# The first turns of a sparse-attention and mixture-of-experts layer: packed constants, keys ahead of queries, gate chains moved

## What was changed

- The constants: six tables that VectorE cast from float32 or scaled after they landed now come as bf16 packed in pairs inside the same array. The first transfer carries 772 float32 columns instead of 964; one table that only the gates use (`tie_at`) comes later in a transfer of its own.
- The biases of keys and values, spread by two broadcast transfers before, come as one row and are spread over the partitions by a product with a row of ones. `bo` and `x` by rows move behind the transfers that spread the queries.
- TensorE begins with eight products on zeros (128x512 bf16). The projection of keys and values of sequence 0 comes ahead of its queries; both products of sequence 1 move behind the first rough logits. The second candidates of sequence 0 are turned behind the rough logits of turn 1. The queries use `bank_o`, the keys `bank_m`.
- The weighting of the first two turns' probabilities moves from GpSimd to VectorE.
- The gates: for unit 0 the turning of `x1`, the gates' steps and the turning of gates each come one turn later and use the banks of the first sequences' projections, not `bank_m`. The choice of the top two is made with one subtraction and one comparison against `tie_at` in place of four operations of 128x256. For unit 1 the first steps run at `n == 3`, and the gates are turned at `n == 4` instead of 5.

The diff, cut to its core:

```diff
 def _(sp):
     sp.dma_start(xt_sb[:, 0, :], x_t[0]).then_inc(xt_in[0], 16)
-    sp.dma_start(wkvs_in_sb[:], w_kvs).then_inc(wkvs_in, 16)
-    sp.dma_start(table[:], consts).then_inc(table_in, 16)
+    sp.dma_start(table[:, 0:n_early], consts[:, 0:n_early]).then_inc(table_in, 16)
     sp.dma_start(xt_sb[:, 1, :], x_t[1]).then_inc(xt_in[1], 16)
-    for s in range(SEQS):
-        sp.dma_start(xn_sb[:, s], x[s].rearrange("(t p) c -> p t c", p=P)).then_inc(xn_in, 16)
...
-        sp.wait_ge(q_ready, s + 1)
+        sp.wait_ge(q_bf_ready, s + 1)
...
+    for s in range(SEQS):
+        sp.dma_start(xn_sb[:, s], x[s].rearrange("(t p) c -> p t c", p=P)).then_inc(xn_in, 16)
+    sp.dma_start(bo_sb[:], bo.to_broadcast([P, C])).then_inc(bo_in, 16)
     sp.dma_start(wo_sb[:], wo_t).then_inc(wo_in, 16)
+    sp.dma_start(table[:, n_early:], consts[:, n_early:]).then_inc(late_in, 16)
...
 def _(pe):
-    turn_bq()
-    pe.wait_ge(wq_ready, 1)
-    queries(0)
-    pe.wait_ge(wkvs_ready, 2)
-    for s in range(SEQS):
-        project(s, 1)
+    pe.wait_ge(still_zeroed, 1)
+    for _ in range(N_WARM):
+        mm(bank_a[0][:], still[:, 0:P], still[:])
+    turn_rows()
+    pe.wait_ge(wkvs_in, 16)
+    pe.wait_ge(wkvs_ready, 1)
+    project(0, 1)
+    pe.wait_ge(wq_ready, 1)
+    queries(0)
     pe.wait_ge(table_in, 16)
     turn(0, 1)
-    pe.wait_ge(tables_ready, 1)
     for i in range(TURNS + 2):
-        if 1 <= i and k1 + 2 <= NCAND:
+        if 2 <= i and k1 + 2 <= NCAND:
             turn(s1, k1 + 2)
         ... logits(i, i - 1)
+        if i == 1:
+            turn(0, 2)
         if i == 0:
+            project(1, 1)
             queries(1)
-        if i == 13:
-            gate_logits(0)
+            turn(1, 1)
...
-        if i == 14:
-            turn_gates(0)
-        if i == 0:
-            turn(1, 1)
         if i < TURNS and k + 2 <= NCAND:
             project(s, k + 2)
...
+        if i == 13:
+            turn_x1(0)
+        if i == 15:
+            turn_gates(0)
         if i >= 2:
             values(i - 2)
-        if i == 12:
-            turn_x1(0)
+        if i == 13:
+            gate_logits(0)
...
-        if n == 5:
+        if n == 4:
             turn_gates(1)

+    def turn_rows():
+        pe.wait_ge(one_set, 1)
+        pe.wait_ge(rows_in, 32)
+        mm(bank_b[1][:, 0:KVS], ones_row[:], rows_in_sb[:, C:C + KVS]).then_inc(bias_done, 1)
+        pe.wait_ge(bq_row_ready, 1)
+        mm(bank_b[0][:, 0:1], bq_row[:], ones_row[:, 0:1]).then_inc(bq_done, 1)

 def _(act):
-    act.dma_start(bias_k_in[:], b_kvs[:, 0:C].to_broadcast([P, C])).then_inc(bias_in, 16)
-    act.dma_start(bias_all[:, C:KVS], b_kvs[:, C:KVS].to_broadcast([P, KVS - C])).then_inc(bias_in, 16)
-    act.dma_start(bo_sb[:], bo.to_broadcast([P, C])).then_inc(bo_in, 16)
+    act.dma_start(rows_in_sb[:, C:C + KVS], b_kvs).then_inc(rows_in, 16)
+    act.dma_start(wk_in_sb[:], w_kvs[:, 0:C]).then_inc(wk_in, 16)
+    act.dma_start(wkvs_sb[:, C:KVS], w_kvs[:, C:KVS]).then_inc(wkvs_in, 16)
...
 def _(dve):
-    dve.wait_ge(table_in, 16)
-    dve.tensor_copy(ident_bf[:], ident)
-    ... (five more such)
...
-    def gates_softmax(u):
-        ... lsum, linv, score
-        gate_chain(u, dve.tensor_tensor(equal[:], other, own, ALU.is_equal), 5)
-        gate_chain(u, dve.tensor_tensor(ee, ee, tables["lower8"]..., ALU.mult), 6)
-    def gates_choose(u):
-        gate_chain(u, dve.tensor_tensor(better[:], other, own, ALU.is_gt), 7)
-        gate_chain(u, dve.tensor_tensor(better[:], better[:], equal[:], ALU.add), 8)
-        gate_chain(u, dve.tensor_reduce(rank8[:], better[:], AX_X, ALU.add), 9)
+    def gates_rank(u):
+        gate_chain(u, dve.tensor_tensor(ahead_by[:], other, own, ALU.subtract), 2)
+        gate_chain(u, dve.tensor_tensor(better, ahead_by, tables["tie_at"]..., ALU.is_gt), 3)
+        gate_chain(u, dve.tensor_reduce(rank8[:], better[:], AX_X, ALU.add), 4)
+    def gates_weigh(u):
+        ... lsum, linv, picked (rank8 < 1.5, times lexp), gate
...
+    candidates(0, 1)
+    dve.wait_ge(table_in, 16)
+    spread_bf(0)
+    ranks(0, 1)
+    dve.wait_ge(bq_ready, 1)
+    split_q(0)
     for i in range(TURNS + 2):
...
         if n == 3:
             gates_shift(1)
+            gates_rank(1)
         if n == 4:
-            gates_softmax(1)
-            gates_choose(1)
+            gates_weigh(1)
```

More of the change, by code:

```diff
@@ L62, with pairs_of_bf16 @@
 BIG = -MASKED
-CONST_PARTS = [("ident", P), ("before", P), ("seen", P), ("future", P), ("future0", P), ("minus_same", P),
-               ("slot", KEEP), ("times", QB), ("lower8", EXPERTS * EXPERTS), ("head", SLOTS)]
+CONST_PARTS = [("ident", P), ("before", P), ("slot", KEEP), ("times", QB), ("head", SLOTS)]
+BF16_PARTS = ["ident_bf", "negid_bf", "seen_bf", "future_bf", "minus_same_bf", "mask0"]
+LATE_PARTS = [("tie_at", EXPERTS * EXPERTS)]
+def pairs_of_bf16(a):
+    words = np.ascontiguousarray(a, np.float32).view(np.uint32)
+    return ((words + 0x8000) >> 16).astype(np.uint16).view(np.float32)
 def shape_constants():
@@ L74, in shape_constants @@
         "before": (r < c),
[L76 to L81, removed]
+        "ident_bf": (r == c),
+        "negid_bf": -1 * (r == c),
+        "seen_bf": (r < KEEP) | (r - KEEP <= c % QB),
+        "future_bf": KEEP * (c - KEEP > u),
+        "mask0": BIG * (c > u),
+        "minus_same_bf": -1 * (u == c % QB),
         "slot": np.broadcast_to(P - 1 - np.arange(KEEP), (P, KEEP)),
         "times": np.where(np.arange(QB)[None, :] == r, KEEP - np.arange(QB)[None, :], 1),
-        "lower8": np.broadcast_to(np.tril(np.ones((EXPERTS, EXPERTS)), -1).reshape(1, -1), (P, EXPERTS ** 2)),
+        "tie_at": np.broadcast_to(-1e-37 * np.tril(np.ones((EXPERTS, EXPERTS)), -1).reshape(1, -1), (P, EXPERTS ** 2)),
         "head": (r % SLOTS == np.arange(SLOTS)[None, :]),
     }
-    return np.concatenate([np.asarray(t[n], np.float32).reshape(P, w) for n, w in CONST_PARTS], axis=1)
+    early, late = ([np.asarray(t[n], np.float32).reshape(P, w) for n, w in parts] for parts in (CONST_PARTS, LATE_PARTS))
+    return np.concatenate(early + [pairs_of_bf16(t[n]) for n in BF16_PARTS] + late, axis=1)
 def post_ln_layer(nc, x, x_t, wq_t, bq, w_kvs, b_kvs, wo_t, bo, gate_t, w1, w3, w2, consts, out):
@@ L102, in sem @@
             return ctx.enter_context(nc.semaphore(name))
-        table = sb("table", [P, sum(w for _, w in CONST_PARTS)])
+        n_early = sum(w for _, w in CONST_PARTS) + len(BF16_PARTS) * P // 2
+        table = sb("table", [P, n_early + sum(w for _, w in LATE_PARTS)])
         at, tables = 0, {}
@@ L110, in post_ln_layer @@
         ident = tables["ident"]
[L111 to L117, removed]
+        for n in BF16_PARTS:
+            tables[n] = table[:, at:at + P // 2].bitcast(BF16)
+            at += P // 2
+        for n, w in LATE_PARTS:
+            tables[n] = table[:, at:at + w]
+            at += w
+        ident_bf, negid_bf, seen_bf = tables["ident_bf"], tables["negid_bf"], tables["seen_bf"]
+        future_bf, minus_same_bf, mask0 = tables["future_bf"], tables["minus_same_bf"], tables["mask0"]
+        still = sb("still", [P, 512], BF16)
+        ones_row = sb("ones_row", [1, P])
+        rows_in_sb = sb("rows_in_sb", [1, C + KVS])
         bq_row = sb("bq_row", [1, C])
@@ L270, in post_ln_layer @@
         BY_POOL = (6,)
+        N_WARM = 8
         def wait(eng, s, count):
@@ L310, in mask_of, with turned_bank, logit_bank @@
         def mask_of(s, k):
-            return mask0[:] if k == 0 else mask[:, s, k - 1, :]
+            return mask0 if k == 0 else mask[:, s, k - 1, :]
+        def turned_bank(u):
+            return bank_kv[0] if u == 0 else bank_m
+        def logit_bank(u):
+            return bank_kv[1] if u == 0 else bank_m
         def banks_of(n):
@@ L377, in spread_lo @@
                 shape = [P, FIRST, SLOTS, QB]
+                pool.wait_ge(q_lo_done, s + 1)
                 pool.tensor_tensor(
@@ L383, in chosen @@
                 pool.wait_ge(beats_ready, nth(s, c))
-                wait(pool, kv_done, nth(s, c) - 1 if c > 1 else s)
+                wait(pool, kv_done, nth(s, c) + 1 if nth(s, c) > 1 else 0)
                 pool.tensor_scalar(perm[:], tables["slot"], wins[:], None, ALU.is_equal).then_inc(perm_ready, 1)
@@ L440, in _ @@
             pool.wait_ge(table_in, 16)
[L441 to L446, removed]
             for i in range(TURNS + 2):
@@ L450, in _ @@
                     chosen(s, k + 1)
-                if i == 1:
-                    begin(1)
+                if i in (0, 1):
+                    spread_values(i, 1)
+                    spread_lo(i)
                 if 1 <= i and turn_of(i - 1)[1] + 2 <= NCAND:
                     spread_values(turn_of(i - 1)[0], turn_of(i - 1)[1] + 2)
-                if i in (1, 2):
-                    weigh(i - 1)
                 if i == 12:
@@ L490, in use_bank_m @@
                 m_read[:] = reader, count_after
-            def turn_bq():
-                pe.wait_ge(bq_row_ready, 2)
```

(123 more changed lines are left out.)

81 lines of the change are left out of this document (33 added, 48 removed).

## The program it belongs to

```python
q, k, v = heads(x @ Wq.T + bq), heads(x @ Wk.T + bk), heads(x @ Wv.T + bv)
masked = jnp.where(causal, (x @ Wks + bks)[:, None, :], -jnp.inf)
_, idx = jax.lax.top_k(masked, 64)
idx = jnp.minimum(idx, pos[None, :, None])      # early queries take their own key for the missing ones
probs = softmax(q . k[idx] / sqrt(8))
x = layernorm(x + (probs @ v[idx]) @ Wo.T + bo)
scores = softmax(x @ gate_w.T)
top, sel = jax.lax.top_k(scores, 2)
routed = sum over the two e in sel of expert_e(x * scores[e])  # expert: (silu(x@w1) * (x@w3)) @ w2
x = layernorm(x + routed + shared_expert(x))
```

## Baseline

| what | value |
|---|---|
| median of 3 runs | 173.12 us (172.53 to 173.16) |
| the profiled execution's own time | 173.09 us |
| its span on the slowest core (core 1) | 171.3 us |
| spans of the eight cores | 161.2 to 171.3 us |
| mean granted TensorE clock, core 1 | 0.931 |
| busy: PE, DVE, POOL, ACT | 132.1, 105.2, 90.9, 66.6 us |
| idle of POOL ahead of `xe`, ended by the DMA of `gate_b` | 14.0 us |

### One profiled run, no edit

One profiled execution on the slowest core, in us unless ns is written; L12 is line 12 of the kernel. 1 busy time (PEld: TensorE's weight loads), 2 busy tenths in 40 slices (PEclk: granted clock), 3 DMA queues, 4 the chain that ended last, 5 costly groups with the idle time before them and its releaser, 6 DMA issues.

```text
span 171.3 us, 4800 instructions; the slowest of 8 cores (161.2 to 171.3 us)
## 1 busy us (share of the span) xinstructions
PE 132.1 (77%) x1950; PEld 97.8 (57%) x1950; DVE 105.2 (61%) x268; ACT 66.6 (39%) x142; POOL 90.9 (53%) x105
## 2 busy tenths in 40 slices
PE   1715749899999999996827996959949909999920
PEld 1211216567777777774725775749837808888820
DVE  7028464447779988986693645675774229559342
ACT  2501134124444555558421235179606133255200
POOL 8703504989996679987434380476600053853020
PEclk9999999999999999999995589999987995799996
DMA  6684116940000000000000494000000890002002
GB/s 156 70 203 110 29 23 118 279 131 4 4 6 6 4 0 4 6 4 4 0 4 4 154 182 161 0 4 0 0 0 4 151 312 31 2 2 61 0 0 61
DMA packets 11239, 9.81 MB, mean 57 GB/s; under 512 B 5569, under 2 KB 8386, under 8 KB 11218
## 3 DMA queue, kind: packets, MB, share of 16 engines
q1 hardware_dynamic: 10640, 9.25, 21.6%
q10 hardware_dynamic: 578, 0.26, 0.9%
HBM read 7.97 MB, written 0.56 MB: 50 GB/s over the span
## 4 chain that ended last, share of the span: by engine, by line
PE 27%; DVE 13%; issue 7%; ACT 3%; POOL 2%; POOLq 1%; DVEq 0%; ACTq 0%
PE bank_b L483 8%; PE bank_kv L483 7%; PE bank_a L483 5%; PE bank_o L483 4%; DVE probs L1040 2%; ACT x L782 2%; DVE equal L1021 1%; PE bank_m L483 1%; DVE rowmax L938 1%; PE bank_m L647 1%; DVE rden L944 1%; DVE q_hl L1034 1%; DVE equal L1019 1%; PE bank_m L634 1%; POOL xe L433 1%
## 5 line engine op out<-in xcount | busy, mean ns | idle before, releaser
L397 POOL TENSOR_TENSOR maxmask<-rowmax,mask 128x512 bf16<-128x512 f32 x32 | 32.6, 1038 | 17.5 <-PE bank_b L483 10.9
L433 POOL TENSOR_TENSOR xe<-xt_sb,gate_b 128x512 f32<-128x512 f32 x16 | 21.0, 1320 | 19.9 <-DMA gate_b<-gate_dram 14.0
L775 ACT ACTIVATE probs<-bank_b 128x512 f32<-128x512 f32 x32 | 17.5, 595 | 18.1 <-PE bank_b L483 18.1
L483 PE MATMUL bank_kv<-w_sb,probs 128*128 128x128 f32 x144 | 20.9, 293 | 3.8 <-DVE probs L1040 3.8
L938 DVE TENSOR_REDUCE rowmax<-bank_a 128x4 f32<-128x512 f32 x32 | 20.5, 681 | 5.4 <-PE bank_a L483 5.4
L483 PEld LDWEIGHTS bank_kv<-w_sb,probs 128*128 128x128 f32 x144 | 20.1, 205 | 6.5 <-DVE probs L1040 5.1
L483 PE MATMUL bank_b<-qbd_hl,kt_hi 32*128 32x256 f32 x128 | 17.9, 361 | 0.9 <-issue 0.5
L483 PE MATMUL bank_a<-q_hl,w_hi 128*128 128x512 f32 x36 | 12.8, 440 | 4.5 <-DVE q_hl L1034 4.5
L1034 DVE TENSOR_TENSOR q_hl<-xe,q_hl 128x512 fp32r<-128x512 f32 x15 | 12.0, 799 | 5.7 <-ACT q_hl L815 5.5
L483 PE MATMUL bank_kv<-wkvs_sb,xt_sb 128*64 128x257 f32 (+1 forms) x28 | 11.5, 499 | 4.4 <-DMA xt_sb<-in_x_t 4.4
L483 PE MATMUL bank_a<-mask,minus_same_bf 32*128 32x512 bf16 x64 | 14.2, 439 | 0.6 <-ACT kt_bf L766 0.6
(11 more groups left out here) (123 smaller groups left out, 295.7 us busy)
## 6 DMA issues: line engine op xcount, KB each, us to landing
gate_b<-gate_dram SPq DMA_DIRECT2D x16, 256.0 KB, 7.2
gate_b<-in_w SPq DMA_DIRECT2D x2, 576.0 KB, 5.9
qbd_hl<-q_hl SPq DMA_DIRECT2D x8, 96.0 KB, 2.1
w_sb<-in_w SPq DMA_DIRECT2D x1, 576.0 KB, 8.4
xt_sb<-in_x_t SPq DMA_DIRECT2D x2, 256.0 KB, 6.8
xn_sb<-in_x SPq DMA_DIRECT2D x2, 256.0 KB, 11.1
out_y<-xn_sb SPq DMA_DIRECT2D x4, 128.0 KB, 1.9
table<-in_consts SPq DMA_DIRECT2D x1, 482.0 KB, 9.0
```

Of the source, the lines that this page charges most:

```text
L397: pool.tensor_tensor(maxmask[:, i % 2, g], rowmax[:, i % 2, g].unsqueeze(2).to_broadcast([P, PAIRS, P]), mask_of(s, k).unsqueeze(1).to_bro ...
L433: pool.tensor_tensor(x_of(n), x1t[:, u, :], gate_b[u][:, ORDER[e], :], ALU.mult).then_inc(xe_ready, 1)
L483: return pe.matmul(out_, lhs, rhs, start=start, stop=stop, skip_group_check=True)
L775: act.activation(probs[:, i % 2, PER_BANK * g:PER_BANK * (g + 1)].rearrange("p h q -> p (h q)"), bank_b[g][:], ACT.Exp, scale=SCALE).then_ ...
```

## Measured

The kernel now needs 10.3% less time.

| | before | after |
|---|---|---|
| median | 173.0 us (172.5 to 173.2) | 156.4 us (154.3 to 159.1) |
| ratio | | 0.8975 (95% interval 0.884 to 0.911) |
| profiled execution's own time | 173.1 us | 154.3 us |
| span of the slowest core in it | 171.3 us | 152.4 us |
| spans of the eight cores, median | 167.7 us | 148.7 us |

The ratio makes the gain 17.7 us, the medians make it 16.6.

A forecast was written before the change was run, and what follows sets the result against it. The prediction took the kernel's start to be bound by waits, not work. 173.1 - 8.5 (first turns) - 3.5 (unit 1) + 1.5 (unit 0) = 162.6, minus about 0.5 (shorter chains), so 162; it stated 162.5 us, range 158.5 to 167.5.

The forecast's parts named there:

- the second unit: Gates of unit 1, late in the kernel: shorter chain, started at once, product one expert earlier; 3.5 us less.
- shorter chains: Gate chains in turns 13 and 14: text gives back about 1 to 1.5 us, sum counts about 0.5 us less.
- the first unit's lateness: Gates of unit 0 come one turn later and may hold the second expert product: 1 to 1.5 us more.
- step 3: Turns 13 and 14: the shorter gate chains of unit 0 save about 0.5 us in the sum.
- step 5: Unit 1's gates at the end: two fewer 128x256 steps, immediate start, product one expert earlier; 3.5 us less.
- Turn 3 comes 8.5 us earlier: First turns: 4.9 us from turn 0's earlier start, 3.6 from turns 1 to 3; maxima of turn 3 at 31.5 us.
- All of that reaches the end: Turns after turn 3: all move with its maxima, so the whole 8.5 us comes off the total time.

The follow-up runs named there:

- The first turns' part alone: The new kernel with everything of the gates put back as in the kernel before: 168.0 us, ratio to before 0.980 (0.970 to 0.990).

## Review

### Why the prediction was wrong

The forecast was 162.5 us with a range of 158.5 to 167.5; measured were 156.4 us (ratio 0.8975). The direction was right, the size too small. The main cause of the measured gain is the gates: put alone into the old kernel, their new places, banks and shorter chain took it to 0.9375 (0.929 to 0.946) of its time, 10.8 of 173 us, while the forecast gave them 2.5 us net (3.5 for the second unit, 0.5 for shorter chains, less 1.5 for the first unit's lateness). The first turns' part alone gave 0.980 (0.970 to 0.990), 3.5 us, against 8.5 forecast. By stretches, on the median core: until turn 3 the forecast was 8.5 us less and 7.5 came; in turns 11 to 15, 0.5 and 5.2; behind them, 2.0 (3.5 less 1.5) and 7.2. So the step that failed is the price of the gates' places, in the turns above all (step 3 below) and at the end (step 5). The forecast's own working isn't of a piece either: its text lets the shorter chains give back the 1 to 1.5 us of the late gates, its sum counts 0.5 for them and comes to 162, and the figure given is 162.5.

1. *Turn 3 comes 8.5 us earlier, since turn 0 no longer waits for the second sequence and turn 1 not for two splits on one bank.* Right as a mechanism and, at that point, as a size: on core 1 the maxima of turn 3 moved from 40.01 to 31.65 us, on the median core from 39.7 to 32.2. Turn 0's logits started at 10.55 us, forecast 10.5.

2. *All of that reaches the end.* Not quite shown. With the gates left as they were, the median core's span fell from 167.7 to 161.3 us, 6.4 us, but the measured time only by 1.7 to 5.2 us. The time is the slowest core's. The granted clock, as the mean of the eight cores, was 0.894 to 0.904 in the four runs of that kernel, and 0.920 or more in five of the seven runs of the kernel before that were taken with them (0.896 and 0.909 in the others); the slowest core of the profiled run, at 0.881, took 34.9 us for turns 3 to 11, where the median core took 32.4. With the new gates in place the same part seems worth more: 0.9375 (0.929 to 0.946) became 0.8975 (0.884 to 0.911), 6.9 us. That the clock took the difference fits these numbers, but no run isolated it.

3. *The shorter chains in turns 13 and 14 give about half a microsecond.* This is the step that failed. The forecast took the time lost there as the length of VectorE's chain, put the new places and banks at nothing, and missed that turns 11 to 15 took 23.5 us where turns 7 to 11 took 4.03 each. That stretch took 18.3 us after. The long chain put back cost 0.5 us of it; the first unit's places and `bank_m` put back cost 4.5 (22.8 us). Before, TensorE turned `x` in the turn in which ScalarE made it (1.70 us of waiting) and multiplied the gates' logits ahead of subtracting the maxima, where VectorE waited 2.16 us for them. It could turn the gates only after VectorE had read the residual `z` from the same bank, and that reading stood behind the choice of the gates and the maxima in VectorE's queue: 4.30 us of waiting. One turn later and on banks of their own, `x` is turned without a wait, the logits wait 0.27 us, and the turning of the gates waits 1.10 us on seven of the eight cores. Whether the turn or the bank gives more was not tested. VectorE's order alone, changed back in kind, left the stretch at 18.5 us.

4. *Gates of unit 0 one turn later may cost 1 to 1.5 us at the second expert.* It was a cost of about this kind, and a small one. The transfer that stores the gates is issued 0.7 us after the maxima of turn 15 begin, where before it was issued 2.9 us ahead of them. From these maxima to the second expert's hidden rows (`probs` in the trace) it took 15.4 us on the median core after, 14.9 before, and 15.0 with the first unit's gates put back early. The shortest was 14.3 us (on three cores before, four with the gates early, none after), and where the broadcast was slow it cost more: on core 7, the slowest after, GpSimd waited 5.90 us for it and it took 18.0 us. The core that the forecast's rows were read from shows none of this (14.5 us after, 15.8 before).

5. *Unit 1: 3.5 us, because its chain is shorter and its product one expert earlier.* Right mechanism, half the size. The stretch behind turn 15 fell from 72.0 to 64.8 us. The long chain alone, put back, took 4.0 of that 7.2. The chain got 3.3 us shorter, from 8.0 to 4.7, and the gap from its end to ScalarE's copy of the turned gates fell by 1.6 to 2.9 us, to 0.7: about 6 us where the forecast had 3.5. The operations of 128x256 take 0.42 us alone and up to 1.47 beside GpSimd. And others stood in their queues behind the chain and its result (kernel before, timeline of core 1):

```profile
126.12 0.68 DVE L1040 TENSOR_TENSOR probs<-probs,bank_b 128x512 f32<-128x512 f32 x1
126.85 1.90 PE L483 MATMUL bank_kv<-w_sb,probs 128*128 128x128 f32 x8 [2.44 <-DVE probs L1040]
...
129.65 0.59 ACT L800 ACTIVATE gate_rows<-bank_m 8x512 f32<-8x512 f32 x1 [7.04 <-PE bank_m L647]
130.14 0.57 ACT L823 ACTIVATE probs<-bank_a 128x512 f32<-128x512 f32 x1
```

VectorE's product for an expert of unit 0 ran only after the last step of the chain (`gate`, at 126.01 us), TensorE waited 2.44 us for it, and the turning of the gates stood behind that. ScalarE, waiting 7.04 us for the turned gates (2.32 in the new kernel), held the next silu behind it until 130.14 us, though the products it reads were done at 124.4. So the chain held up the experts of unit 0 as well as the broadcast.

### What to carry to other kernels

A side chain that crosses four in-order engines costs what each engine waits at its place, not the length of its operations: look for turns that take longer than the steady ones (here 5.2 to 6.7 us against 4.0), list each wait that stands ahead of the shared work in them, and move every stage of the chain to where its input has long been ready, on a buffer that nobody else holds. When a gain of a stage is counted, count also who stands in a queue behind its result. Read a single wait on several cores before it is called typical: here the one for the gates' broadcast went from 9.5 to 14.0 us within one run. For a time set by the slowest of eight cores, take the medians of stretches to find the mechanism, and the ratio of times to size it.

### What the runs showed of the hardware

- A VectorE operation with two inputs in SBUF that begins while a GpSimd operation of that kind runs ends only after it. In the new kernel with the old gate arithmetic, `better` of 128x256 took 1.47 and 1.37 us beside GpSimd operations of 1.29 and 1.26 us; in the kernel before, `equal` took 1.40. Over all cores of all eight profiled runs, the 72 of these two that began inside a GpSimd operation took 1.10 to 1.47 us and ended 0.27 to 0.30 us after it; the other 200 took 0.41 to 0.43. The reduction of the same 128x256 took 0.42 us every time, also in the eight cases in which it began inside one. The Trainium skill ("SBUF — State Buffer", section "Who interferes with whom") says that a VectorE instruction with two SBUF inputs contends with a GpSimd instruction that reads SBUF, and that `tensor_reduce` never does; the trace agrees in both points.
- TensorE's clock at the start isn't to be read from the profile's record alone. The kernel before, windows of core 1 (the columns behind the busy times are granted clock, DMA share and GB/s):

```profile
14.00:24.00 10.00, 5.81 (x24) 2.14 (x23) 5.69 (x13) 2.42 (x7) 4.06 (x5) 1.00 0.20 44
```

  The record shows 1.00, the level of 2.4 GHz, yet the products of 32x512 there took 0.61 us, against 0.39 from 38.43 us on, where the record is 1.00 too. In the kernel after, the same stretch is recorded at 0.50, the level of 1.2 GHz, with products of the same length (0.61 us at 16.67). The Trainium skill ("TensorE: Matmul & The Clock Gate", section "Seeing it yourself") warns that the clock events of a trace have been unreliable; the trace agrees: where the two differ, the durations decide.
- The same broadcast takes different times on the cores of one run: from the issue of the transfer that stores the second unit's gates to the first product with them, 4.7 to 7.0 us in the new kernel and 4.8 to 8.1 us in the one before. No run shows why.
- Eight products on zeros before the first real ones shortened the first projection from 1.22 to 0.67 us and made the second queries 1.91 instead of 1.02 us, for no gain in the time (0.8975 with them, 0.900 without).
